# An axial attention block in split fp32: one pass of 448 columns for both parts of z in the output projection, and the second sum added by VectorE

**Profiler page.** One profiled execution on the slowest core, in us unless ns is written; L12 is line 12 of the kernel. 1 busy time (PEld: TensorE's weight loads), 2 busy tenths in 40 slices (PEclk: granted clock), 3 DMA queues, 4 the chain that ended last, 5 costly groups with the idle time before them and its releaser, 6 DMA issues.

```text
span 1806.5 us, 52428 instructions
## 1 busy us (share of the span) xinstructions
PE 1770.6 (98%) x18208; PEld 1647.8 (91%) x18208; DVE 1477.1 (82%) x2110; ACT 1217.2 (67%) x2396; POOL 727.9 (40%) x568
## 2 busy tenths in 40 slices
PE   7989999999999999999999999999999999999999
PEld 5778999999999999999999999999999999999877
DVE  5888888888888888888888888888888888888865
ACT  4766767677776767676767767676767677776631
POOL 1343343434343444434343434444343434343343
PEclk9999999999999999999999999999999999999999
DMA  4111121111212121211112121212121121212111
GB/s 135 42 43 53 48 72 47 59 63 56 66 51 71 46 76 46 74 47 64 53 56 66 54 68 51 71 46 76 46 66 51 57 65 56 66 51 73 41 53 51
DMA packets 62336, 107.23 MB, mean 59 GB/s; under 512 B 8528, under 2 KB 42320, under 8 KB 62288
## 3 DMA queue, kind: packets, MB, share of 16 engines
q1 hardware_dynamic: 62144, 106.56, 19.0%
q10 hardware_dynamic: 144, 0.02, 0.0%
HBM read 80.86 MB, written 25.69 MB: 59 GB/s over the span
## 4 chain that ended last, share of the span: by engine, by line
PE 91%; DVE 6%; issue 1%; DMA 1%; POOL 1%; ACT 0%; SPq 0%; DVEq 0%; ACTq 0%; POOLq 0%
PE ps_mlp L371 11%; PE ps_mlp L373 11%; PE ps_s L411 11%; PE ps_mlp L372 11%; PE ps_z L444 8%; PE ps_z L371 6%; PE ps_z L373 6%; PE ps_z L372 6%; PE ps_s L371 6%; PE ps_z L426 5%; PE ps_s L373 5%; PE ps_s L372 5%; DVE z_lo L892 1%; DVE score L854 1%; DVE score L845 1%
## 5 line engine op out<-in xcount | busy, mean ns | idle before, releaser
L1067 POOL TENSOR_TENSOR x_lo<-xs,x_hi 128x448 fp32r<-128x448 f32 x112 | 149.4, 1334 | 502.3 <-DVE x_hi L839 502.3
L685 ACT ACTIVATE z_hi<-ps_z 128x448 fp32r<-128x448 f32 x448 | 207.6, 551 | 140.5 <-PE ps_z L444 140.5
L649 ACT ACTIVATE u<-ps_s,u_bias 128x448 f32<-128x448 f32 x448 | 272.2, 650 | 24.8 <-PE ps_s L373 24.7
L883 DVE TENSOR_TENSOR pt_lo<-ps_z,pt_hi 128x448 fp32r<-128x448 f32 x224 | 129.6, 619 | 151.2 <-ACT pt_hi L676 151.2
L371 PE MATMUL ps_z<-z_hi,o_lo 128*128 128x224 f32 x896 | 246.2, 275 | 7.1 <-DVE z_lo L892 7.1
L1072 POOL TENSOR_TENSOR xt_lo<-xt,xt_hi 128x512 fp32r<-128x512 f32 x112 | 185.7, 1659 | 165.5 <-ACT xt_hi L661 165.5
L892 DVE TENSOR_TENSOR z_lo<-ps_z,z_hi 128x448 fp32r<-128x448 f32 x448 | 247.4, 614 | 0.0
L372 PE MATMUL ps_z<-z_lo,o_hi 128*128 128x224 f32 x896 | 247.3, 276 | 0.0
L373 PE MATMUL ps_z<-z_hi,o_hi 128*128 128x224 f32 x896 | 247.3, 276 | 0.0
L411 PEld LDWEIGHTS ps_s<-xs,u 128*56 128x56 f32 x7168 | 195.7, 133 | 17.2 <-issue 17.2
L411 PE MATMUL ps_s<-xs,u 128*56 128x56 f32 x7168 | 210.4, 217 | 0.0
(11 more groups left out here) (139 smaller groups left out, 4818.9 us busy)
## 6 DMA issues: line engine op xcount, KB each, us to landing
xs<-xseq SPq DMA_DIRECT2D x112, 224.0 KB, 2.6
xt<-xtok SPq DMA_DIRECT2D x224, 112.0 KB
x_tail<-xtail SPq DMA_DIRECT2D x53, 448.0 KB, 3.5
out<-net SPq DMA_DIRECT2D x106, 224.0 KB, 2.0
xs<-xtail SPq DMA_DIRECT2D x3, 448.0 KB, 3.4
out<-u SPq DMA_DIRECT2D x6, 224.0 KB, 1.9
ay<-wq SPq DMA_DIRECT2D x2, 256.0 KB, 4.0
ay<-wk SPq DMA_DIRECT2D x2, 256.0 KB, 4.8
```

What stands on the lines that cost most here:

```text
L649: nc.scalar.activation(u[:, :, h, :], ps_un[h % 2][:, 0:BLK].rearrange("p (s i) -> p s i", i=L), ACT.Identity, bias=u_bias[:, br, h:h + 1] ...
L685: nc.scalar.activation(weighed(z_hi, buf, 2 * hs + kk, sq), weighed_ps(kk, sq), ACT.Copy).then_inc(made, 1)
L1067: nc.gpsimd.tensor_tensor(x_lo[:, hs, :], xs[:, hs, :], x_hi[:, hs, :].bitcast(F32), ALU.subtract).then_inc(xlo_made, 1)
```

**Timings so far.**

- time, median of 3 runs: 1805.17 us (1804.94 to 1806.16)
- profiled execution, its own time: 1809.43 us
- profiled execution, its span: 1806.5 us
- TensorE matmul busy: 1770.6 us, 98%
- VectorE busy: 1477.1 us, 82%
- ScalarE busy: 1217.2 us, 67%
- GpSimd busy: 727.9 us, 40%
- TensorE in the chain of waits: 91%
- mean granted TensorE clock: 0.995

**Reference program.**

```python
def _mha(x, qw, qb, kw, kb, vw, vb, pw, pb, rel):
    q, k, v = ...   # _conv1x1 of x with qw, kw, vw: (B, H, NH, HD, W)
    att = jnp.einsum('bhndi,bhndj->bhnij', q, k) * HD ** (-0.5)
    att = jax.nn.softmax(att + bias[None, None], axis=-1)       # bias from rel
    out = jnp.einsum('bhnij,bhndj->bhnid', att, v)
    out = out.reshape(Bx, Hx, Wx, NH * HD).transpose(0, 3, 1, 2)
    return _conv1x1(pw, pb, out) + x

ax, ay = jnp.split(x, 2, axis=1)
ax = _mha(ax, ...)                       # along W
ay = _mha(ay.transpose(0, 1, 3, 2), ...).transpose(0, 1, 3, 2)   # along H
net = _conv1x1(cp_w, cp_b, jnp.concatenate([ax, ay], axis=1)) * ls1 + x
h = gelu(_conv1x1(m1_w, m1_b, net))
return _conv1x1(m2_w, m2_b, h) * ls2 + net
```

**Patch.** z_hi and z_lo become the two halves of one tile. In `project`, the high part of the weights meets both in one matmul of 448 columns, whose two halves land in two halves of the PSUM bank; the low part meets z_hi in a second matmul of 224 columns. ScalarE copies the first half of the bank with the bias as before, and VectorE adds the second half onto that copy in SBUF (`add_low`), two adds of 112 columns a projection, placed at four points of its order. The waits on o_out now wait for VectorE's add; ScalarE's copy has a semaphore of its own.

```diff
-        z_hi = sb("z_hi", [P, 4, NH, 4, SEQ, LQ], F32R)
-        z_lo = sb("z_lo", [P, 4, NH, 4, SEQ, LQ], F32R)
+        z_parts = sb("z_parts", [P, 2, 4, NH, 4, SEQ, LQ], F32R)
+        z_hi, z_lo = z_parts[:, 0], z_parts[:, 1]
...
+        def head_parts(buf, h, m):
+
+            if buf == 0:
+                return z_parts[:, :, h, m].rearrange("p k c s i -> p k c (s i)")
+            return z_parts[:, :, :, m, h].rearrange("p k c s i -> p k c (s i)")
...
+                both = ps_o[h % 2][:, 0:2 * PW].rearrange("p (k c n) -> p k c n", k=2, c=4)
                 for m in range(NH):
-                    last = three(ps_o[h % 2][:, 0:PW].rearrange("p (c n) -> p c n", c=4), o_hi[:, br, h, m],
-                                 o_lo[:, br, h, m], head(z_hi, buf, h, m), head(z_lo, buf, h, m),
-                                 m == 0, m == NH - 1)
+                    mm(both, o_hi[:, br, h, m], head_parts(buf, h, m), start=(m == 0), stop=False)
+                    last = mm(both[:, 0], o_lo[:, br, h, m], head(z_hi, buf, h, m), start=False, stop=(m == NH - 1))
                 last.then_inc(o_done, 1)
...
-                    nc.scalar.activation(to, src, ACT.Identity, bias=o_bias[:, br, k:k + 1]).then_inc(o_out, 1)
+                    nc.scalar.activation(to, src, ACT.Identity, bias=o_bias[:, br, k:k + 1]).then_inc(o_half_out, 1)
...
+            def add_low(s, k, br, pair):
+
+                dve.wait_ge(o_half_out, 4 * s + 2 * (k % 2) + 2)
+                for e in range(2):
+                    src = ps_o[k % 2][:, PW + e * PW // 2:PW + (e + 1) * PW // 2].rearrange("p (s i) -> p s i", i=LQ)
+                    if br == 0 and isinstance(pair, int) and pair == BLOCKS // 2 - 1:
+                        to = ay[:, AX_LATE + e * BLK:AX_LATE + (e + 1) * BLK].rearrange("p (s x) -> p s x", s=ROWS)
+                    elif br == 0:
+                        to = ax[:, bass.ds(pair % 2 * 2 * BLK + e * BLK, BLK)].rearrange("p (s x) -> p s x", s=ROWS)
+                    else:
+                        blk = 2 * pair + e
+                        to = y_rows(blk // IMG % 2, blk % IMG * ROWS, ROWS)
+                    to = to.rearrange("p s (n i) -> p n s i", n=NH)[:, k]
+                    nc.vector.tensor_tensor(to, src, to, ALU.add).then_inc(o_out, 1)
...
-            def phase(q, cur, later, c=None, buf=0):
+            def phase(q, cur, prev, later, c=None, buf=0):
                 s = 2 * q
                 softmax_a(s + 1, cur[0])
                 weighed_lo(s, 0, buf)
                 softmax_b(s + 1)
                 if later is not None:
                     columns_hi(q + 1, 1)
+                if prev is not None:
+                    add_low(s, 2, *prev)
                 if c is not None and known(c):
                     hidden_hi(c - 1, 0, 2)
                     hidden_lo(c - 1)
                     hidden_hi(c - 1, 2, 1)
                     hidden_hi(c - 1, 3, 1)
+                if prev is not None:
+                    add_low(s, 3, *prev)
                 probs_lo(s + 1)
...
                 if later is not None:
                     row_products(s + 1)
+                add_low(s, 0, *cur)
                 if c is not None and not late:
                     add_net(c, nets[0], ps_mlp, 16 * c + 16, mo[:, 0:2])
+                add_low(s, 1, *cur)
                 if later is not None:
                     probs_lo(s + 1)
...
+            for k in (2, 3):
+                add_low(STEPS, k, *attended(PHASES - 1))
```

More of the change, by code:

```diff
@@ L181, in axial_block_kernel @@
         o_done = sem("o_done")
+        o_half_out = sem("o_half_out")
         o_out = sem("o_out")
@@ L637, in _ @@
             act.sem_inc(cpinhi_made, 2)
+            act.sem_inc(o_half_out, 4)
             act.sem_inc(o_out, 4)
@@ L1030, in _ @@
                     dve.wait_ge(mlp_lo_prep, 3)
-                phase(q, attended(q), attended(q + 1), q - LAG if q >= LAG else None, q % 2)
+                phase(q, attended(q), attended(q - 1) if q else None, attended(q + 1), q - LAG if q >= LAG else None,
+                      q % 2)
             with dve.Fori(0, 23) as i:
-                phase(2 * i + 7, (0, i + 2), (1, i + 5), 2 * i + 2, 1)
-                phase(2 * i + 8, (1, i + 5), (0, i + 3), 2 * i + 3, 0)
+                phase(2 * i + 7, (0, i + 2), (1, i + 4), (1, i + 5), 2 * i + 2, 1)
+                phase(2 * i + 8, (1, i + 5), (0, i + 2), (0, i + 3), 2 * i + 3, 0)
             for q in range(53, PHASES):
-                phase(q, attended(q), attended(q + 1) if q + 1 < PHASES else None, q - LAG, q % 2)
+                phase(q, attended(q), attended(q - 1), attended(q + 1) if q + 1 < PHASES else None, q - LAG, q % 2)
+            for k in (2, 3):
+                add_low(STEPS, k, *attended(PHASES - 1))
             dve.wait_ge(z_done, 2 * STEPS)
```

**Predicted.** TensorE, its matmuls without idle time, was taken to bound the steady part. From 1805.2 us, less 18.8 for merged passes, plus 2 for stalls and the tail, came 1788.4; forecast 1788 us, between 1783 and 1803.

**Outcome.** Run time stayed within half a per cent, down by 0.49%.

The changed kernel takes 1796.43 us (median of 6 runs, 1795.05 to 1796.61) against 1805.01 us before (6 runs): 8.6 us or 0.5% less, ratio 0.9951 with a 95% interval from 0.9938 to 0.9964.

A forecast was written before the change was run, and what follows sets the result against it.

The forecast's parts named there:

- this term, 18.8 us: TensorE's projections: two 224-column passes become one of 448, saving 21 ns for each of 896 (4 m, 4 projections, 56 phases).
- The term for stalls and the tail, 2 us: Added to the time for small stalls, such as queries held a little behind the score add, and for the tail.
- the adds would hardly cost anything in the loop: First step of a phase: 1.53 us idle before pt_lo and a shorter hid_lo stand against VectorE's adds; queries held little.
- their bill: VectorE, first step of a phase: both pairs of adds, with the wait for ScalarE's copy, cost 1.0 to 1.5 us.
- The forecast's way to the slower side, 1825 us: hid_lo stays 1.93 us, strided adds 0.5; late score add costs 56 times 0.7 us, 39 us; slower overall 0.18.

**Why the prediction was right, and where its sum was off.**

The forecast was 1788 us, between 1783 and 1803, and faster with a chance of 0.72. The kernel took 1796.4 us: the right side, inside the range, but 8.6 us gained where 16.8 were forecast.

**The main cause of the 8.6 us gained is the merged pass, as forecast.** Two passes of 224 columns at 111 ns each became one of 448 at about 203 (from one projection's 1.254 us less four passes at 111 ns); TensorE sets the pace and its columns stayed the same, so only the fixed part of one pass in three went away. With the merged pass alone undone, and the adds kept, the kernel took 1810.3 us, 13.9 us more than the changed one. A projection took 1.33 us before and 1.25 us after. Because 5.7 us went lost again in the closing part, the kernel's time fell by 8.6 us and not by 13.9.

**The step that was off is the size of this term, 18.8 us, which measured 13.9.** It was 21 ns for each of 896 merged passes, so it rested on 56 phases and on every other pass staying as it was. Three things were off. The first six phases gave nothing, as the kernel with the pass undone showed; TensorE waits there for VectorE and ScalarE (15 us of waits between 35 and 150 us before, 17 after), and three steps there, from 55.7 to 88.7 us, take 33.02 us in one kernel and 33.03 in the other. That leaves 50 phases. A projection lost 0.078 us, not 0.084. And the compression (the 1x1 convolution ahead of the MLP, twelve passes of 448 columns) that stands behind a projection, untouched by the diff, went from 2.41 to 2.47 us in each phase, while one expansion (half of the MLP's first product, as many passes) in two phases went from 2.47 to 2.42. Together: 50 times 4 times 0.078 is 15.6; less 50 times 0.062, plus 25 times 0.056, gives 13.9 us, and the steps behind 157 us in the two traces add up to the same.

**The term for stalls and the tail, 2 us, was too small and in the wrong place.** The forecast looked for stalls in the loop; from 400 to 1600 us the trace shows no wait of TensorE. Instead the order of VectorE's work at the end put the adds of the last two projections ahead of the residual sum of the first late block, and TensorE waited 4.04 us for what hangs on it, where it had waited 0.64. During the wait the granted clock fell to its lower level, and the 24 passes behind it ran at a mean of 0.62 and took 2.7 us longer than at 1.00. With that sum put ahead of the adds the kernel took 1790.7 us, 5.7 us less. The two terms close the account by the medians: 13.9 gained, 5.7 lost, 8.2 against 8.6 measured. By the two profiled executions alone the closing part lost 4.5 us (105.7 against 101.3), for the most part because that of the kernel before had a stretch at the lower clock of its own, 3.50 us at a mean of 0.51 from 1760.7 us on; whether this comes in every execution is not shown.

**That the adds would hardly cost anything in the loop was right, and for the reason given, though their bill was larger.** With the adds left out the kernel took 1790.7 us, the same as with them in a better order at the end. One takes 0.27 us on ax (runs of 14 elements) and 0.37 us on ay (steps of 56 elements), where the forecast had 0.26 and 0.4. But it expected VectorE to wait 0.4 us for ScalarE's copy ahead of the first pair, from 1022.2 us in the trace before. The first adds stand ahead of hid_hi, where VectorE is free at 1021.67 us in that trace. In the changed kernel it stands idle for 1.36 us, of which ScalarE's copy explains 0.9 and the start of the add behind it 0.5; with both pairs this is about 2.9 us where ay is projected, not 1.0 to 1.5. VectorE pays with its idle time of 1.53 us before pt_lo (the low part of the transposed probabilities) and with hid_lo (the low part of the hidden layer), which takes 1.09 us instead of 1.93 once GpSimd's x_lo has run during the wait. It is close: 0.15 us are left between the score add and the queries that wait for it, where there were 0.32.

That this relief is needed is shown by the kernel in which x_hi alone, which releases x_lo, was moved behind the first adds: hid_lo took 1.91 us, TensorE waited 1.0 us for pt_lo in every second phase, and the time rose from 1796.4 to 1823.1 us. About 0.8 us of that delay are hid_lo's, 0.3 x_hi's own. The forecast's way to the slower side, 1825 us, also had hid_lo stay at 1.93 us; that its number is near this one is partly luck, as it had adds of 0.5 us and a late score add of 0.7 us in every phase.

The Trainium skill, page "SBUF — State Buffer", section "SBUF: two separate sides", says that VectorE and GpSimd share a pair of ports under an exclusive lock: a VectorE instruction with two SBUF inputs and a GpSimd instruction that reads SBUF hold each other up, and the one that starts first keeps the pair to its end. The traces agree in the main: hid_lo (two SBUF inputs) took 1.91 to 1.93 us beside x_lo, which reads SBUF, in three kernels and 1.09 us without it in four, and it ended 0.95 us after x_lo, near its own 1.09. The subtractions for z_lo, with one input in PSUM, took 0.61 us with GpSimd at work beside them and without. x_lo, though it started first, took 1.47 us instead of 1.16 as well; it started beside VectorE's hid_hi, and no run here shows which instruction held it.

**Open:** why twelve passes of 448 columns take 2.41 us in one place and 2.47 us in another. The adds don't do it (2.47 us without them), nor the last pass ahead (with the wide pass last the compression took anything from 2.40 to 2.47 us), nor the merged pass by itself (with it undone the compression took 2.41 us in one of two phases and 2.49 in the other).

**What to carry to other kernels.**

- Where TensorE runs without gaps, merging two passes that share their weights saves the fixed part of one pass, here about 20 ns; multiply it by the phases in which TensorE really sets the pace, and not by all.
- Work given to an engine with idle time is free only as the order allows: read what stands behind each new instruction, in the loop and once more in the closing part, where a wait of 4.04 us and the lower clock behind it cost 5.7 us and moving two lines brought them back.
- A new wait can be worth something: while VectorE waited here, GpSimd's x_lo ran alone, and hid_lo behind it took 1.09 us instead of 1.93. Look for that before counting an instruction at its mean duration.

**What the runs showed of the hardware that was not expected.**

- Twelve 448-column passes with their weight loads take 2.40 to 2.49 us, mostly 2.41 (201 ns a pass) or 2.47 (206 ns). What a group takes goes by its place in the loop, the same in nearly all phases of a kernel, and changes when a neighbour changes: the compression, 2.41 us before, takes 2.47 after. In the closing part of the kernel before the groups take 2.46 us. For the compression it is worth 3 us in this kernel.
- A single wait of TensorE cost nearly twice its length: 3.8 us more of waiting in the closing part came with 2.7 us more for the next 24 passes, at a mean granted clock of 0.62 instead of 1.00.
- An add released by ScalarE started 0.5 us behind the end of the copy that it waited for, with two register operations of VectorE's sequencer in between.
- The Trainium skill, page "TensorE: Matmul & The Clock Gate", section "Back-to-back issue gap", gives N / 2.4 + 2.5 ns for an isolated matmul behind another at 2.4 GHz, from which one estimates 189 ns for 448 columns and 96 for 224. At a granted clock of 1.00 these traces have 201 to 206 and 111 ns, each with its own load of weights. The measured ones decide: merging two passes saved about 20 ns here, and by that formula it would save 2.5.
